# Last stage: float32 transposes that carry the rounding constant, and the two tiles' norms on different engines

## The edit

- The float32 tiles that hold integer plus constant (`xc`, `y`) are transposed directly, in float32, with the float32 identity; ScalarE's copies out of PSUM add `unmagic` (minus the constant) and write bf16. The tiles `xq` and `q2` and GpSimd's subtractions are gone.
- PSUM holds four 128-column blocks of float32 per bank; the transposes of q2 go in four chunks per tile through the two banks, with a copy for each; those of x go in two, one per tile of the pair, through one bank.
- LayerNorm of tile 0: ScalarE computes z * rstd - mean * rstd (`shift0` is the bias), then GpSimd multiplies by ln_g and adds ln_b. Before: VectorE, ScalarE and GpSimd one pass each. Tile 1: both VectorE passes now stand in the step "shift".
- The largest absolute value is taken per tile, tile 1 first; the squares go in that order too.

```diff
@@ -1766,7 +1767,6 @@
     q_scale1 = sb("f_q_scale1", [P, 2])
     deq1 = sb("f_deq1", [P, 2])
     xc = sb("f_xc", [P, 2, DM])
-    xq = sb("f_xq", [P, 2, DM], BF16)
     xqT = sb("f_xqT", [P, 2, KT, P], BF16)
 
     h = sb("f_h", [P, 2, INNER])
@@ -1785,26 +1786,26 @@
     rec2 = sb("f_rec2", [P, 2])
     q_scale2 = sb("f_q_scale2", [P, 2])
     deq2 = sb("f_deq2", [P, 2])
-    q2 = sb("f_q2", [P, 2, INNER], BF16)
-
     q2T = sb("f_q2T", [P, 2, IT, P], BF16)
 
...
     s = {n: sem("f_" + n) for n in names}
     H_BANK, QT_BANK, Y_BANK, XT_BANK = 0, IBANKS, IBANKS + 2, IBANKS + 3
-    xT_psum = ps[:, XT_BANK, :].bitcast(BF16).rearrange("p (t k n) -> p t k n", t=2, k=KT)
-    q2T_psum = ps[:, QT_BANK:QT_BANK + 2, :].rearrange("p a n -> p (a n)").bitcast(BF16).rearrange("p (k n) -> p k n", k=IT)
+    xT_psum = ps[:, XT_BANK, :].rearrange("p (k n) -> p k n", k=KT)
+
+    def q2T_psum(c):
+        return ps[:, QT_BANK + c % 2, :].rearrange("p (k n) -> p k n", k=IT // IBANKS)
 
     def rounds(eng, step):
 
         order = [("h", 1, 0), ("mm1", 1, 1), ("q2_transpose", -1, 0), ("stats", 0, 0), ("h", 1, 1), ("q2_transpose", -1, 1),
                  ("mm2", -1, 0), ("shift", 0, 0), ("add", -1, 0), ("mm2", -1, 1), ("gelu", 1, 0), ("quantize_x", 2, 0),
                  ("affine0", 0, 0), ("xq", 2, 0), ("add", -1, 1), ("x_transpose", 2, 0), ("deq1", 2, 0), ("mm1", 2, 0),
-                 ("affine", 0, 0), ("quantize", 0, 0)]
+                 ("square", 0, 0), ("quantize", 0, 0)]
 
         def full_round(r):
             for what, ahead, t in order:
@@ -1843,7 +1844,7 @@
         @block.gpsimd
         def _(pool):
             nc.gpsimd.memset(magic[:, :], MAGIC).then_inc(s["made"], 1)
-            pool.wait_ge(s["made"], 1)
+            nc.gpsimd.memset(unmagic[:, :], -MAGIC).then_inc(s["made"], 1)
 
             def power(out, base):
                 return nc.gpsimd.tensor_tensor(out[:, :], base[:, :], neg_half[:, 0:2], ALU.pow)
@@ -1853,11 +1854,6 @@
                     pool.wait_ge(s["factor1"], b * 2 + 1)
                     power(c1, ve1).then_inc(s["factor1"], 1)
                 if what == "xq":
-                    for i in range(2):
-                        pool.wait_ge(s["rounded1"], b * 2 + i + 1)
-                        nc.gpsimd.tensor_tensor(xq[:, i, :], xc[:, i, :], magic[:, :].to_broadcast([P, DM]),
-                                                ALU.subtract).then_inc(s["xq_done"], 1)
-
                     if isinstance(b, int) and b == 0:
                         pool.wait_ge(s["b2_gated"], 1)
                     pool.wait_ge(s["centred"], b * 2 + 2)
@@ -1867,18 +1863,18 @@
                 if what == "stats":
                     pool.wait_ge(s["ve2_done"], b + 1)
                     power(rstd2, ve2).then_inc(s["rstd2_done"], 1)
+                    pool.wait_ge(s["rstd2_done"], b * 2 + 1)
+                    nc.gpsimd.tensor_tensor(shift0[:, :], shift0[:, :], rstd2[:, 0:1], ALU.mult).then_inc(s["rstd2_done"], 1)
                 if what == "affine0":
-                    pool.wait_ge(s["affine0"], b * 2 + 1)
+                    if isinstance(b, int) and b == 0:
+                        pool.wait_ge(s["ln_loaded"], 32)
+                    pool.wait_ge(s["normed"], b + 1)
+                    nc.gpsimd.tensor_tensor(y[:, 0, :], y[:, 0, :], ln_g[:, :], ALU.mult).then_inc(s["scaled"], 1)
+                    pool.wait_ge(s["scaled"], b + 1)
                     nc.gpsimd.tensor_tensor(y[:, 0, :], y[:, 0, :], ln_b[:, :], ALU.add).then_inc(s["affine0"], 1)
                 if what == "quantize":
                     pool.wait_ge(s["ve3_done"], b + 1)
                     power(rms2, ve3).then_inc(s["rms2_done"], 1)
-                    for i in range(2):
-
-                        pool.wait_ge(s["q2T_full"], b * 2)
-                        pool.wait_ge(s["rounded2"], b * 2 + i + 1)
-                        nc.gpsimd.tensor_tensor(q2[:, i, :], y[:, i, :], magic[:, :].to_broadcast([P, INNER]),
-                                                ALU.subtract).then_inc(s["q2_done"], 1)
 
             rounds(pool, step)
 
@@ -1891,7 +1887,7 @@
 
             nc.vector.tensor_copy(w_deq[:, 0:1], kept.w_deq[:, 0:1]).then_inc(s["made"], 1)
             nc.vector.tensor_tensor(w_deq[:, 1:2], kept.w_deq[:, 1:2], gate, ALU.mult).then_inc(s["made"], 1)
-            dve.wait_ge(s["made"], 3)
+            dve.wait_ge(s["made"], 4)
 
             def step(what, b, t):
                 if what == "quantize_x":
@@ -1907,7 +1903,7 @@
                     nc.vector.tensor_scalar(ve1[:, :], mv1[:, :, 1], 1.0 + EPS, EPS * EPS, ALU.mult, ALU.add
                                             ).then_inc(s["factor1"], 1)
 
-                    dve.wait_ge(s["xq_done"], b * 2)
+                    dve.wait_ge(s["xT_full"], b * 2)
                     for i in range(2):
                         nc.vector.tensor_scalar(xc[:, i, :], x[:, bass.ds(b * 2 + i, 1), :], mv1[:, i, 0:1], None,
                                                 ALU.subtract).then_inc(s["centred"], 1)
@@ -1957,33 +1953,33 @@
                     for i in range(2):
                         nc.vector.bn_aggr(mv2[:, i, :], stats2[:, i, :, :]).then_inc(s["stats2_done"], 1)
                     dve.wait_ge(s["stats2_done"], b * (2 * IBANKS + 2) + 2 * IBANKS + 2)
+                    if not (isinstance(b, int) and b == 0):
+                        dve.wait_ge(s["normed"], b)
+                    nc.vector.tensor_scalar(shift0[:, :], mv2[:, 0, 0:1], -1.0, None, ALU.mult)
                     nc.vector.tensor_scalar(ve2[:, :], mv2[:, :, 1], EPS, None, ALU.add).then_inc(s["ve2_done"], 1)
                 if what == "shift":
                     if isinstance(b, int) and b == 0:
                         dve.wait_ge(s["ln_loaded"], 32)
 
-                    dve.wait_ge(s["q2_done"], b * 2)
-                    for i in range(2):
-                        nc.vector.scalar_tensor_tensor(out=y[:, i, :], in0=z[:, i, :], scalar=mv2[:, i, 0:1], in1=ln_g[:, :],
-                                                       op0=ALU.subtract, op1=ALU.mult).then_inc(s["shifted"], 1)
-                if what == "affine":
-
-                    dve.wait_ge(s["rstd2_done"], b + 1)
-                    dve.wait_ge(s["shifted"], b * 2 + 2)
+                    dve.wait_ge(s["q2T_full"], b * 8)
+                    nc.vector.scalar_tensor_tensor(out=y[:, 1, :], in0=z[:, 1, :], scalar=mv2[:, 1, 0:1], in1=ln_g[:, :],
+                                                   op0=ALU.subtract, op1=ALU.mult).then_inc(s["shifted"], 1)
+                    dve.wait_ge(s["rstd2_done"], b * 2 + 1)
+                    dve.wait_ge(s["shifted"], b + 1)
                     nc.vector.scalar_tensor_tensor(out=y[:, 1, :], in0=y[:, 1, :], scalar=rstd2[:, 1:2], in1=ln_b[:, :],
                                                    op0=ALU.mult, op1=ALU.add).then_inc(s["affine1"], 1)
                 if what == "quantize":
-                    dve.wait_ge(s["affine0"], b * 2 + 2)
-                    dve.wait_ge(s["affine1"], b + 1)
-                    nc.vector.tensor_reduce(amax2[:, :], y[:, :, :], AX.X, ALU.max, apply_absolute_value=True
-                                            ).then_inc(s["small2"], 1)
+                    for i in (1, 0):
+                        dve.wait_ge(s[f"affine{i}"], b + 1)
+                        nc.vector.tensor_reduce(amax2[:, i:i + 1], y[:, i, :], AX.X, ALU.max, apply_absolute_value=True
+                                                ).then_inc(s["small2"], 1)
                     dve.wait_ge(s["squared"], b * 2 + 2)
                     nc.vector.tensor_scalar(ve3[:, :], sum_sq[:, :], 1.0 / INNER, EPS, ALU.mult, ALU.add).then_inc(s["ve3_done"], 1)
-                    dve.wait_ge(s["small2"], b * 4 + 1)
+                    dve.wait_ge(s["small2"], b * 5 + 2)
                     dve.wait_ge(s["rms2_done"], b + 1)
-                    then(nc.vector.tensor_tensor(a2[:, :], amax2[:, :], rms2[:, :], ALU.mult), "small2", b * 4 + 2)
-                    then(nc.vector.tensor_scalar(a2[:, :], a2[:, :], AMIN, None, ALU.max), "small2", b * 4 + 3)
-                    then(nc.vector.reciprocal(rec2[:, :], a2[:, :]), "small2", b * 4 + 4)
+                    then(nc.vector.tensor_tensor(a2[:, :], amax2[:, :], rms2[:, :], ALU.mult), "small2", b * 5 + 3)
+                    then(nc.vector.tensor_scalar(a2[:, :], a2[:, :], AMIN, None, ALU.max), "small2", b * 5 + 4)
+                    then(nc.vector.reciprocal(rec2[:, :], a2[:, :]), "small2", b * 5 + 5)
                     nc.vector.scalar_tensor_tensor(out=q_scale2[:, :], in0=rec2[:, :], scalar=QMAX, in1=rms2[:, :],
                                                    op0=ALU.mult, op1=ALU.mult).then_inc(s["q_scale2_done"], 1)
 
@@ -1994,7 +1990,7 @@
 
         @block.scalar
         def _(act):
-            act.wait_ge(s["made"], 1)
+            act.wait_ge(s["made"], 4)
 
             def step(what, b, t):
                 n = b * 2 + t
```

(67 more changed lines are left out.)

## The computation

```python
def rms_norm(x):
    return x * jax.lax.rsqrt(jnp.mean(x * x, axis=-1, keepdims=True) + EPS)

def act_quant(x):
    scale = 127.0 / jnp.clip(jnp.max(jnp.abs(x), axis=-1, keepdims=True), 1e-05)
    q = jnp.clip(jnp.round(x * scale), -128.0, 127.0) / scale
    ...

def bitlinear158(x, w, b):
    xq = act_quant(rms_norm(x))
    wq = weight_quant(w)
    return jnp.einsum('bsd,od->bso', xq, wq) + b
...
h = jax.nn.silu(bitlinear158(x, w1, b1))          # 512 -> 2048
h = jax.nn.gelu(h, approximate=False)
h = layer_norm(h, ln_g, ln_b)
return bitlinear158(h, w2, b2)                    # 2048 -> 512
...
x = x + jnp.tanh(g_ffn[1]) * _L1_ffn_ref(_layernorm(x, axis=-1), ...)
```

## Baseline

| | |
|---|---|
| time, median of 3 (lowest to highest) | 1885.54 us (1882.82 to 1891.7) |
| the profiled execution's own time | 1882.01 us |
| its span | 1880.2 us |
| granted TensorE clock, mean of the span | 0.899 |
| busy share of the span: TensorE, VectorE, ScalarE, GpSimd | 80%, 53%, 41%, 20% |
| one round, 1682.20 to 1719.40 (37.20 us): busy TensorE, VectorE, ScalarE, GpSimd | 21.55, 32.23, 26.09, 20.38 us |
| the round 1824.30 to 1854.90 (30.60 us), the same | 12.11, 19.37, 13.75, 13.04 us |
| the chain of waits, 1640 to the end: the largest shares | issue 26.7%, GpSimd f_q 12.2%, TensorE second matmul 10.0%, GpSimd f_y 7.5%, ScalarE squares 6.7% |

### Its profile

The page is one execution under the profiler, slowest core; times in us unless marked ns, Lnnn a source line. Parts: engine busy times, 40 slices in busy tenths (PEclk is TensorE's granted clock), DMA queues, the critical chain, the costliest instruction groups (busy, mean ns, idle before and its releaser), DMA issues. The chain is left out here.

```text
span 1880.2 us, 25810 instructions
## 1 busy us (share of the span) xinstructions
PE 1496.7 (80%) x9612; PEld 884.6 (47%) x9612; DVE 988.2 (53%) x1610; ACT 779.6 (41%) x996; POOL 374.6 (20%) x312
## 2 busy tenths in 40 slices
PE   3589888886729999994899999999999973656444
PEld 2445454442728888882444453544535431222222
DVE  2455566551353354332645645556454526888873
ACT  1144444454213334331243444435334334677673
POOL 0000002000033223101221111211111012554642
PEclk8799999999559999997899999999999986778777
DMA  6233323331325445514110100101000040000000
GB/s 191 72 72 75 77 67 69 66 59 45 139 92 180 167 141 192 185 40 160 35 36 1 36 14 24 36 1 36 13 24 2 2 152 11 12 11 11 22 12 23
DMA packets 43672, 122.29 MB, mean 65 GB/s; under 512 B 6848, under 2 KB 11712, under 8 KB 39616
## 3 DMA queue, kind: packets, MB, share of 16 engines
q1 hardware_dynamic: 36240, 101.67, 18.1%
q0 software_dynamic: 5760, 18.88, 3.3%
q10 hardware_dynamic: 1584, 0.46, 0.1%
HBM read 81.28 MB, written 23.07 MB: 55 GB/s over the span
## 5 line engine op out<-in xcount | busy, mean ns | idle before, releaser
L507 DVE TENSOR_REDUCE w_neg_max<-ps 128x2 f32<-128x512 f32 x256 | 173.6, 689 | 116.6 <-PE ps L699 114.7
L607 ACT ACTIVATE w_probs<-ps 128x512 f32<-128x512 f32 (+1 forms) x256 | 131.8, 543 | 149.4 <-PE ps L719 149.4
L987 DVE TENSOR_REDUCE c_neg_max<-ps 128x4 f32<-128x1024 f32 x128 | 155.4, 1223 | 48.1 <-PE ps L1121 47.5
L1059 ACT ACTIVATE c_probs<-ps 128x1024 f32<-128x1024 f32 x128 | 124.5, 1037 | 36.6 <-PE ps L1139 36.5
L2064 PE MATMUL ps<-f_w,f_xqT 128*128 128x512 bf16 x256 | 89.4, 527 | 29.6 <-DVE f_h L1939 20.6
L695 PE MATMUL ps<-w_kT,w_qT 99*64 99x256 bf16 x1024 | 106.2, 288 | 5.5 <-DVE w_neg_max L507 4.2
L1121 PE MATMUL ps<-c_kT,c_qT 48*128 48x256 f32 x512 | 63.4, 337 | 53.5 <-DVE c_neg_max L987 38.1
L699 PE MATMUL ps<-w_mask_q,identb 128*128 128x512 bf16 x256 | 101.4, 396 | 0.0
L716 PE MATMUL ps<-w_qT,w_kT 102*128 102x512 bf16 (+1 forms) x256 | 90.7, 357 | 9.1 <-DVE w_neg_max L507 5.0
L1121 PEld LDWEIGHTS ps<-c_kT,c_qT 48*128 48x128 f32 x512 | 41.4, 200 | 103.5 <-DVE c_neg_max L987 51.5
L719 PE MATMUL ps<-w_mask_k,identb 128*128 128x512 bf16 (+1 forms) x256 | 89.9, 354 | 0.0
(11 more groups left out here) (286 smaller groups left out, 3296.4 us busy)
## 6 DMA issues: line engine op xcount, KB each, us to landing
m_wgu<-in_m_wgu SPq DMA_DIRECT2D x8, 1408.0 KB, 6.1
y_d<-m_y SPq DMA_DIRECT2D x8, 1280.0 KB, 6.3
c_qT<-c_q_hi SPq DMA_DIRECT2D x64, 128.0 KB, 4.4
c_w_raw<-in_f_w SPq DMA_DIRECT2D x8, 1024.0 KB, 6.8
m_w_raw<-in_f_w SPq DMA_DIRECT2D x8, 1024.0 KB, 7.3
m_wd<-in_m_wd SPq DMA_DIRECT2D x8, 768.0 KB, 6.8
c_ctxT<-in_ctxT SPq DMA_DIRECT2D x8, 512.0 KB, 3.7
c_qT<-c_q_lo SPq DMA_DIRECT2D x32, 128.0 KB, 4.8
```

The costliest lines, as they stand in the source:

```text
L507: nc.vector.tensor_reduce(neg_max[:, t, h:h + 2], bank(*j).rearrange("p (h k) -> p h k", h=2), AX.X, ALU.max, negate=True).then_inc(done[j ...
L607: nc.scalar.activation(weights(n), src, ACT.Exp).then_inc(done[jobs.slot(j)], 1)
L987: nc.vector.tensor_reduce(neg_max[:, t, :, 2 * ip:2 * ip + 2, gi], banks(*j).rearrange("p r (i k) -> p r i k", i=2), AX.X, ALU.max, negate ...
L1059: nc.scalar.activation(probs[:, n % RING, :, :], banks(*j), ACT.Exp).then_inc(done[jobs.slot(j)], 1)
```

## Measured

The edit cost 2.0% of the run time.

The changed kernel took 1921.19 us (median of 4, 1918.87 to 1927.49), the kernel before, run beside it, 1884.18 us (median of 4, 1878.12 to 1891.7). The ratio is 1.020, with a 95% interval of 1.0155 to 1.0244: the kernel became slower, and whether by a little less or a little more than 2% is open. The profiled execution took 1918.87 us, with a span of 1917.1 us and a mean granted clock of 0.892.

What follows compares the result with a forecast made beforehand. No engine is full in the last stage; each round is one ring of waits. Five full rounds give +25 us, the next loses 1, the next gains 3, start and end give 1: +22, or 1907; predicted 1906, range 1878 to 1920.

Steps and rivals of the forecast that it cites:

- One of the small operations is held to the end of the second pass, and with it the x path: Full round, last stage: two GpSimd passes run back to back, 22.9 to 32.0 us, holding a small VectorE operation to 32.
- GpSimd starts near 22.9 us into the round, not 19.4: Full round: both tiles' transposes precede the second matmul, moving it from 12.1 to 15.5 us and GpSimd's start to 22.9.
- A full round grows by 5 us: Last stage: after the hold, x rounding, transposes, squares and small chain end the round at 42.3 us, plus 5.
- GpSimd's subtractions go, and the x path becomes shorter by them: Last stage: GpSimd's subtractions of the constant for xq and q2 are gone; no separate size given.
- The round after the full ones loses 1 us, the next gains 3; start and end together give 1: Outside the five full rounds: 1 us lost, then 3 gained with the affine pass early, 1 gained at start and end.
- The other side, by which the kernel would have become faster: VectorE slips all its small operations between the passes: Full rounds stay near 37 us or below, freed passes at start and tail bring 1876 us; chance of faster 0.18.

## Review

### Why the prediction was wrong

The change moved the constant's removal from GpSimd into ScalarE's copies behind float32 transposes, and gave tile 0's norm to ScalarE and two GpSimd passes. The prediction said 1906 us, within 1878 to 1920; the kernel took 1921.19, against 1884.18 before. The direction was right, and so was the hold that the forecast was built on; one term of the sum was too small, and the path behind that term was not the one named. The sum had +22 us, and the stage grew by 35.3 us.

The last stage works in rounds, one pair of tiles in each step; in five of them every step has work, and these are called full. The first matmul is that of the first linear layer, the second that of the second.

**The main cause of the measured slowdown** is that VectorE's last small operation on the way to the scale for x stands still while GpSimd makes its second pass over tile 0: 4.13 us for two elements, in each of five full rounds. With one added wait that lets this operation go first, and no work taken away, the changed kernel took 1894.9 us: 26.3 of the 37 us came back, and full rounds fell from 44.25 to 39.7 us on the mean. By the trace some 24 of them are the hold: 4.0 us in each of the five full rounds and 3.8 us ahead of them. The rest goes with a faster first matmul in two of these rounds.

The second cause: GpSimd's passes start later in the round because of the float32 transposes and a lower TensorE clock, 24.6 us into it on the mean instead of 19.4, which makes 26 us in five rounds. Of these, 10.6 us came back on the x path, between the rounding of x and the squares, so some 15 us are left.

Step by step:

- *One of the small operations is held to the end of the second pass, and with it the x path.* Right. From GpSimd's start to the rounding of x a full round took 9.12 us, for 5.18 before; forecast was about 9.1. The product was held by the first pass (3.36 us), the third operation after it by the second (4.13 us).
- *GpSimd starts near 22.9 us into the round, not 19.4.* This is the step that failed: it started at 24.76 us. The forecast led the path through the second matmul, from 12.1 to 15.5 us. The traces lead it past that matmul: what GpSimd's start follows is the addition to x, and this began when VectorE's two passes over y ended, 16.1 us into the round before and 21.4 us after. VectorE's passes now wait for the last transpose to have read y, and began at 16.67 us instead of 11.59. Of these 5.1 us, 3.5 are the transposes, their copies in four pieces and the SiLU between them; so much, and no more, was measured in the last three full rounds with the transposes alone changed. The other 1.6 us are TensorE's lower clock: the first matmul, ahead of the transposes, took 6.45 us instead of 5.31 (granted 0.56, before 0.68), and the last eight transposes 1.69 us instead of 1.23. A last 0.2 us is that VectorE's second pass now depends on its first. The second matmul took 4.83 us instead of 3.62, which cost nothing: with a wait between GpSimd's passes it took 3.62 or 4.69 us, and GpSimd started 8.3 us after its start either way; with the norm alone changed it started at 10.4 or 11.9 us by turns in four rounds, and GpSimd at 19.64 either way.

  With the transposes alone changed, GpSimd did start at 22.9 us, as forecast, but by luck: the second matmul came at 14.9, not 15.5, and GpSimd 8.1 us behind it, not 7.4. What the forecast lacked is 1.7 us in a round on the mean, some 9 us in five.
- *A full round grows by 5 us.* It grew by 7.0: some +5.2 up to GpSimd's start, +3.9 to the rounding of x, -2.1 from there to the squares. (The forecast's own terms add up to a round of 42.0 us, where it wrote 42.3; behind GpSimd's start the round took 19.6 us, for the 19.1 of these terms.)
- *GpSimd's subtractions go, and the x path becomes shorter by them* (said of the change, and contained in the forecast's terms behind the second pass). It became 2.1 us shorter, but not by this alone. With the norm alone changed, and the subtractions kept, the same 2.1 us are won: they then take 2.04 us and not 4.17, since VectorE's pass over tile 1 no longer runs beside them.
- *The round after the full ones loses 1 us, the next gains 3; start and end together give 1.* They lost 2.0 and gained 1.25; the last stretch gained 1.4, and the start lost 1.0. The forecast gain of 3 us was too large, since VectorE's pass over tile 1 ran beside GpSimd's first pass and made it 6.45 us long instead of 4.5.
- *The other side, by which the kernel would have become faster: VectorE slips all its small operations between the passes.* This did not come. Two of them ran free, at 0.17 us each: the maximum started just before the second pass, and the reciprocal ran beside it unheld. The scale came too late.

The halves do not add up: the transposes alone cost 18.5 us (1903.54 against 1885.03), the norm alone 11.3 us (1896.31), which makes 29.8; the whole change costs 37.0. The five full rounds show it too: 18.5 and 10.0 us, against 34.9. In a later full round the transposes alone give +3.5 up to GpSimd's start, +2.1 from there (GpSimd, free early, adds b2 to x and holds VectorE 2.27 us), -2.1 on the x path; the norm alone gives +0.2, +3.9 and -2.1. Together the 2.1 us on the x path are won only once, but the 2.1 us by which the pass of b2 held VectorE are not paid either, as that pass now stands behind the second pass over y; these two cancel. What is left over is the 1.6 us of the lower clock ahead of GpSimd's start.

What stays open is why TensorE's clock is lower in some of these kernels. It isn't its work alone: with GpSimd's multiplication left out, the same TensorE work in rounds of 40.9 us ran at 5.31 and 3.62 us, and with the transposes alone and a wait ahead of the pass of b2, in rounds of as much, at 6.3 and 4.8 us. Ahead of the x transposes TensorE had stood idle for 8.8 us in the changed kernel, 8.1 us in the one before, 7.0 us in the one with the transposes alone, and 4.9 us in that one with the wait; this order isn't that of the clocks.

The Trainium skill, page "SBUF — State Buffer", section "Who interferes with whom", says that a VectorE instruction with two inputs in SBUF contends with a GpSimd instruction that reads SBUF, and that one with a single input outside the two-port modes does not. The traces agree: the scale (two SBUF inputs) was held 4.13 us by the second pass, the reciprocal (one input) started 0.18 us into that pass and took 0.17 us. One input alone is not enough to be free, though: the operation that takes the maximum with a constant has one, and it was held 2.27 us by the pass of b2 in the kernel with the transposes alone.

### What to carry to other kernels

When work is put on GpSimd, look at which small VectorE operations fall into its time, above all those that a third engine waits for: the price is not GpSimd's own, it is the operation that stands until the pass ends, and a wait that orders the two can give back most of it. It gives nothing where a step of GpSimd comes next on the same path: with the norm alone changed, where GpSimd still subtracts the constant from x, the kernel took 1896.31 us without such a wait and 1895.93 us with it. Shortening or removing GpSimd's work lets its next step start earlier, and that can hold VectorE anew, as adding b2 to x did here. When a copy of a tile is taken away, ask who reads the tile itself from then on: here the transposes did, and VectorE's next writes to it waited 5 us longer, which a path drawn through the second matmul does not show. And a forecast for a round should carry a term for matmuls at the lower clock wherever the spacing of TensorE's work changes: here it was nearly half as large as the hold.

### What the runs showed of the hardware

- The hold works in both directions. VectorE operations on two elements of each row took 3.36 and 4.13 us beside GpSimd's passes, for 0.16 us with nothing beside them; a GpSimd pass of 4.5 us took 6.49 us beside a VectorE pass of 2.35 us that had begun 0.28 us before it, so it took longer by 2.0 us, and 2.07 us were left of VectorE's pass; and two GpSimd subtractions took 4.17 us beside such a pass and 2.04 us without it.
- Removing a hold of 2.1 us from each round changed nothing in the time (1903.54 and 1902.84 us): the two matmuls of 5.3 and 3.6 us became up to 6.4 and 4.8 us in four of the five full rounds, at a granted clock of 0.57 in the window of the first.
- Eight float32 transposes of 128x128 took 1.04 us at the higher clock (granted 1.00) and 1.97 us at the lower (granted 0.50); ScalarE's copies of 512 columns took 0.69 us each, two in a row 1.26 us, so four cost 2.5 us, where one copy of 128x2048 bf16 cost 1.87 us before. Their own time counted less than what lay between them: from the end of the first matmul to the end of the last transpose it took 7.3 us, for 4.0 before, with the waits for a free bank and the SiLU between the tiles.
